# First layer in pairs of row tiles with raw adjacency and degrees partly from natural rows; passage from second to third layer reordered

## What was changed

The products of the first layer go two row tiles at a time (32 pairs). The adjacency is split without scale, its low part overwriting the raw tile in place (AL over A); the scale `dis` of the row moves to the features, which are scaled and split by chunk. All four chunks of features are multiplied by W ahead of the first product. Degrees of chunks 0 and 1 are still column sums, now added on VectorE alone in 128 x 1024 pieces; those of chunks 2 and 3 come from natural rows of `adj`, loaded in addition (eight rows of 1 MB) and summed on ScalarE with an accumulator. The loads, the early transposes for the second layer and the order on each engine follow that. At the passage from the second to the third layer the four low parts leave GpSimd for VectorE, and the orders of ScalarE and VectorE are changed; TensorE's is not.

```diff
+        with ExitStack() as lay:
+            XW = sb(lay, "XW", [P, NT, D])
+            AL0 = sb(lay, "AL0", [P, NT, CW], F32R)
...
+            AL = [AL0] + [sb(lay, f"AL{c}", [P, NT, CW], F32R) for c in range(1, NC)]
+        with ExitStack() as lay:
             A = [ring] + [sb(lay, f"A{c}", [P, NT, CW]) for c in range(1, NC)]
-            MH = sb(lay, "MH0", [P, SLOTS0, CW], F32R)
-            ML = sb(lay, "ML0", [P, SLOTS0, CW], F32R)
+            MH = sb(lay, "MH0", [P, PAIRS0, 2, CW], F32R)
             TT = sb(lay, "TT0", [P, 2, CW])
             W0T = sb(lay, "W0T_sb", [P, DK, D])
...
+        pairs0 = [(UJ * q + 2 * i, c) for q, c in order for i in range(UJ // 2)]
+        last_pair = {c: max(n for n, p in enumerate(pairs0) if p[1] == c) for c in range(NC)}
+        first_use = {c: min(n for n, p in enumerate(pairs0) if p[0] >= c * TC) for c in range(NC)}
+
+        turned_after = (28, 30, 31)
+        rows_summed_after = {4: 8, 6: 9, 7: 10, 8: 11, 14: 12, 15: 13, 16: 14, 17: 15}
...
+        def natural_slot(t):
+
+            return A[NC - 1][:, NT - UJ:NT, :] if t % 2 == 0 else ring[:, 0:UJ, :]
+
...
+            def load_natural(t):
+
+                if t % 2:
+                    sp.wait_ge(done0, 2)
+                else:
+                    sp.wait_ge(xw_out, 2 * NC)
+                    sp.wait_ge(wlr_out, 1)
+                if t >= 10:
+                    sp.wait_ge(nat_summed, t - 9)
+                sp.dma_start(natural_slot(t).rearrange("p r n -> p (r n)"), adj_rows[t, :, :])\
+                    .then_inc(nat_loaded[t % 2], 16)
+
...
+            load_x(0)
+            sp.dma_start(W0T[:, :, :], weight("W0T")).then_inc(w0_loaded, 16)
+            load_unit(0, 0)
+            load_x(1)
+            load_unit(0, 1)
+            load_x(2)
+            load_unit(0, 2)
+            load_unit(0, 3)
+            load_x(3)
             for q in range(NU):
                 load_unit(1, q)
-            for q in range(NU):
+            load_natural(8)
+            load_unit(2, 0)
+            load_natural(9)
+            load_unit(2, 1)
+            load_natural(10)
+            load_natural(11)
+            load_unit(2, 2)
+            load_unit(2, 3)
+            load_unit(3, 0)
+            load_unit(3, 1)
+            load_unit(3, 2)
+            for t in range(12, NT):
+                load_natural(t)
+            sp.wait_ge(nat_summed, 7)
+            load_unit(3, NU - 1)
...
+                act.activation(MH[:, n % PAIRS0, :, :], A[c][:, t:t + 2, :], ACT.Copy).then_inc(high0, 1)
+
+            def scale_features(c):
+
+                act.wait_ge(dis_ready, c + 1)
+                act.wait_ge(xw_copied, 2 * c + 2)
+                for t in chunk_tiles(c):
+                    act.activation(UH[:, t, :], raw_features(t), ACT.Copy,
+                                   scale=dis[:, t:t + 1]).then_inc(scaled_high, 1)
+
+            def sum_natural(t):
+
+                act.wait_ge(nat_loaded[t % 2], 16 * ((t - 8) // 2 + 1))
+                row = natural_slot(t).rearrange("p r n -> p (r n)")
+                act.activation(row, row, ACT.Copy, accum_out=deg[:, t:t + 1]).then_inc(nat_summed, 1)
 
             transform(0)
             transform(1)
-            for n in range(len(products0)):
-                for c in (2, 3):
-                    if n == transformed_after[c] + AHEAD:
-                        transform(c)
-                if n - 4 in turned_after[:2]:
-                    for i in range(DK):
-                        job_high(act, DK * turned_after.index(n - 4) + i)
+            transform(2)
+            high(0)
+            high(1)
+            transform(3)
+            scale_features(0)
+            high(2)
+            high(3)
+            for n in range(PAIRS0, len(pairs0)):
                 high(n)
-            for i in range(DK):
-                job_high(act, 2 * DK + i)
+                if n in rows_summed_after:
+                    sum_natural(rows_summed_after[n])
+                for c in range(1, NC):
+                    if n == first_use[c] + 1:
+                        scale_features(c)
+            for n in range(DK * (NC - 1)):
+                job_high(act, n)
 
...
+            pe.wait_ge(made, 4)
             pe.wait_ge(w0_loaded, 16)
+            turn_x(0)
             transform(0)
+            turn_x(1)
             transform(1)
+            turn_x(2)
+            transform(2)
+            turn_x(3)
             degrees(0)
+            transform(3)
+            attention_vectors()
             pe.wait_ge(zeros_made, 1)
-            for n in range(len(products0)):
+            pe.wait_ge(features0, 2)
+            for n in range(len(pairs0)):
                 product(n)
+                if n == 2:
+                    degrees(1)
                 if n in turned_after:
                     for i in range(DK):
                         prepare_job(pe, DK * turned_after.index(n) + i)
-                for c in (2, 3):
-                    if n == transformed_after[c]:
-                        transform(c)
-                for c in range(1, NC):
-                    if n == degrees_after[c]:
-                        degrees(c)
 
...
+            def natural_columns(c):
+
+                t = slice(TC * c, TC * c + TC)
+                v.wait_ge(nat_summed, TC * (c - 1))
+                v.tensor_scalar(dis[:, t], deg[:, t], EPS_DEG, None, ALU.add).then_inc(deg_read, 1)
+
...
+            def split_features(c):
+
+                for t in chunk_tiles(c):
+                    v.wait_ge(scaled_high, t + 1)
+                    v.scalar_tensor_tensor(out=UL[:, t, :], in0=raw_features(t), scalar=dis[:, t:t + 1],
+                                           in1=UH[:, t, :].bitcast(F32), op0=ALU.mult,
+                                           op1=ALU.subtract).then_inc(features0, 1)
 
             def low(n):
-                t, c = products0[n]
+                t, c = pairs0[n]
                 v.wait_ge(high0, n + 1)
-                v.scalar_tensor_tensor(out=ML[:, n % SLOTS0, :], in0=A[c][:, t, :], scalar=dis[:, t:t + 1],
-                                       in1=MH[:, n % SLOTS0, :].bitcast(F32), op0=ALU.mult,
-                                       op1=ALU.subtract).then_inc(low0, 1)
+                a = A[c][:, t:t + 2, :]
+                v.tensor_tensor(AL[c][:, t:t + 2, :], a, MH[:, n % PAIRS0, :, :].bitcast(F32),
+                                ALU.subtract).then_inc(low0, 1)
 
...
+            add_degrees(0, 0)
+            add_degrees(0, 1)
+            add_degrees(0, 2)
+            low(0)
+            low(1)
+            add_degrees(0, 3)
             sum_degrees(0)
             degree_columns(0)
-            transform(1)
-
-            adds = {}
-            for c, start, gap in ((1, 1, 2), (2, 9, 2), (3, 20, 2)):
-                for q in range(NU):
-                    adds[start + gap * q] = (c, q)
-            for n in range(len(products0)):
-                for c in (2, 3):
-                    if n == transformed_after[c] + AHEAD:
-                        transform(c)
-                if n in adds:
-                    add_degrees(v, *adds[n], 0, deg_even)
+            v.wait_ge(gw_loaded, 32)
+            for k in range(2 * DK):
+                v.tensor_scalar(avec[:, k * P:k * P + P], ones[:, :], asa[:, k:k + 1], None,
+                                ALU.mult).then_inc(avec_made, 1)
+            split_features(0)
+            add_degrees(1, 0)
+            low(2)
+            low(3)
+            add_degrees(1, 1)
+            add_degrees(1, 2)
+            v.wait_ge(wlr_out, 1)
+            v.tensor_copy(GW[:, 0:2, :], PS[:, 7, :].rearrange("p (a d) -> p a d", a=2)).then_inc(gw_made, 1)
+            add_degrees(1, 3)
+            sum_degrees(1)
+            low(4)
+            degree_columns(1)
+            low(5)
+            for n in range(PAIRS0 + 2, len(pairs0) + 1):
                 for c in range(1, NC):
-                    if n == degrees_after[c] + 2:
-                        sum_degrees(c)
-                    if n == degrees_after[c] + 3:
-                        degree_columns(c)
-                if n - 5 in turned_after[:2]:
-                    for i in range(DK):
-                        job_low(v, DK * turned_after.index(n - 5) + i)
+                    if n == first_use[c] + 2:
+                        split_features(c)
+                    if c >= 2 and n == first_use[c]:
+                        natural_columns(c)
+                if n == len(pairs0):
+                    break
                 low(n)
...
             v.wait_ge(w1_loaded, 64)
             split_weights(v, Wedge_raw, EdgeH[:, :, :], EdgeL[:, :, :], w1_split)
             split_weights(v, Wsup_raw, SupH[:, :, :], SupL[:, :, :], w1_split)
-            for i in range(DK):
-                job_low(v, 2 * DK + i)
+            for n in range(DK * (NC - 1)):
+                job_low(v, n)
...
-            sum_dots(act, NT - 4)
+            high(NT - 1, 0)
```

(236 more changed lines are left out.)

57 lines of the change are left out of this document (20 added, 37 removed).

## The computation

```python
x = _layernorm(x + _L0_gnn_ref(x, adj, W, b))         # first layer
x = _layernorm(x + _L1_gnn_ref(x, adj, ...))          # second: attention over edges, softmax by row
x = _layernorm(x + _L2_gnn_ref(x, adj, adj, ...))     # third: gated mix of attention and plain sum
x = _layernorm(x + _L3_gnn_ref(x, adj, W, b))         # fourth

def _L0_gnn_ref(x, adj, W, b):
    deg = adj.sum(axis=1)
    dis = (deg + EPS) ** (-0.5)
    a_norm = dis[:, None] * adj * dis[None, :]
    h = a_norm @ x
    return h @ W.T + b

def _L2_gnn_ref(x, adj_a, adj_b, ...):                # adj_a is adj_b here
    type_sum_a = adj_a @ x
    h = x @ W_sa
    scores = (h @ a_sa[0, :Hd])[:, None] + (h @ a_sa[0, Hd:])[None, :]
    e = where(adj_a != 0, exp(-leaky_relu(scores, 0.01)), 0.0)
    x_a = (e / (sum(e, axis=1) + 1e-05)) @ h
    ...
```

## Where the time went without the edit

| | before |
|---|---|
| time, median of three runs | 725.1 us |
| the profiled execution's own time | 726.43 us |
| its span in the profile | 724.6 us |
| TensorE busy with matmuls | 663.5 us (92%) |
| VectorE busy | 604.1 us (83%) |
| ScalarE busy | 373.4 us (52%) |
| GpSimd busy | 194.2 us (27%) |
| chain that ended last, by engine | TensorE 46%, VectorE 26%, issue 5%, ScalarE 2%, GpSimd 2% |

### One profiled run, no edit

The page is one execution under the profiler, slowest core; times in us unless marked ns, Lnnn a source line. Parts: engine busy times, 40 slices in busy tenths (PEclk is TensorE's granted clock), DMA queues, the critical chain, the costliest instruction groups (busy, mean ns, idle before and its releaser), DMA issues.

```text
span 724.6 us, 10577 instructions
## 1 busy us (share of the span) xinstructions
PE 663.5 (92%) x3952; PEld 584.0 (81%) x3952; DVE 604.1 (83%) x1072; ACT 373.4 (52%) x603; POOL 194.2 (27%) x176
## 2 busy tenths in 40 slices
PE   5589899999799999999886979999999999799994
PEld 4479899999799999999864758887887878588883
DVE  3788867989778989999979969899799798876673
ACT  2234334534535656656687589658668425234320
POOL 3753681106003333434285000000000024400000
PEclk9699999999899999999998999999999999899998
DMA  8992004000113131232222222212212163355501
GB/s 296 381 337 81 1 1 161 1 1 1 59 59 117 59 118 66 110 117 102 73 96 88 98 77 87 88 59 89 85 59 88 59 195 117 117 174 175 175 25 34
DMA packets 36482, 74.74 MB, mean 103 GB/s; under 512 B 3024, under 2 KB 9808, under 8 KB 34384
## 3 DMA queue, kind: packets, MB, share of 16 engines
q1 hardware_dynamic: 36432, 74.07, 29.5%
HBM read 71.96 MB, written 2.10 MB: 102 GB/s over the span
## 4 chain that ended last, share of the span: by engine, by line
PE 46%; DVE 26%; issue 5%; ACT 2%; POOL 2%; POOLq 0%; DVEq 0%; ACTq 0%
PE PS L157 13%; PE PS L737 8%; PE PS L1441 8%; PE PS L171 6%; PE PS L708 5%; PE PS L725 3%; DVE EL L1491 2%; DVE EM L1483 2%; DVE Zacc L1555 2%; DVE ring L901 2%; DVE ring L921 2%; PE PS L425 2%; DVE WL L912 2%; DVE stats L185 1%; DVE X L204 1%
## 5 line engine op out<-in xcount | busy, mean ns | idle before, releaser
L198 POOL TENSOR_TENSOR rstd<-rstd,mhalf 128x4 f32<-128x4 f32 x12 | 15.4, 1280 | 335.1 <-DVE rstd L193 335.1
L425 PE MATMUL PS<-UH,MH 128*128 128x256 f32 x256 | 76.1, 297 | 6.0 <-DVE ML L482 6.0
L1152 DVE TENSOR_TENSOR ML<-ring,MH 128x1024 fp32r<-128x1024 f32 x54 | 65.8, 1221 | 18.1 <-ACT MH L1236 17.5
L737 PE MATMUL PS<-UH,WH 128*128 128x256 f32 x256 | 76.2, 298 | 0.8 <-DVE WL L912 0.8
L803 ACT ACTIVATE WH<-PS 128x512 fp32r<-128x512 f32 x64 | 37.8, 593 | 74.9 <-PE PS L725 74.9
L425 PE MATMUL PS<-UH,ML 128*128 128x256 f32 x256 | 74.7, 292 | 0.0
L425 PE MATMUL PS<-UL,MH 128*128 128x256 f32 x256 | 74.6, 292 | 0.0
L737 PE MATMUL PS<-UH,WL 128*128 128x256 f32 x256 | 73.2, 286 | 0.0
L737 PE MATMUL PS<-UL,WH 128*128 128x256 f32 x256 | 73.2, 286 | 0.0
L869 POOL TENSOR_TENSOR row_dots<-X,GW 128x256 f32<-128x256 f32 x64 | 50.6, 821 | 47.5 <-DVE X L946 45.3
L1236 ACT ACTIVATE MH<-ring 128x1024 fp32r<-128x1024 f32 x32 | 33.9, 1060 | 54.5 <-PE PS L1441 45.3
(11 more groups left out here) (190 smaller groups left out, 2016.9 us busy)
## 6 DMA issues: line engine op xcount, KB each, us to landing
ring<-adjT SPq DMA_DIRECT2D x20, 1024.0 KB, 5.1
ring<-adj SPq DMA_DIRECT2D x16, 1024.0 KB, 4.7
ring<-adjT SPq DMA_DIRECT2D x32, 512.0 KB, 3.6
A<-adjT SPq DMA_DIRECT2D x12, 1024.0 KB, 14.3
X<-x SPq DMA_DIRECT2D x4, 512.0 KB, 11.6
out<-X SPq DMA_DIRECT2D x4, 512.0 KB, 5.4
bias<-b SPq DMA_DIRECT2D x3, 128.0 KB, 4.8
A<-W_saT SPq DMA_DIRECT2D x1, 256.0 KB, 3.3
```

The lines of the kernel that those rows point to most:

```text
L425: last = pe.matmul(PS[:, 2 * c + i // 2, (i % 2) * D:(i % 2) * D + D], m[:, n % SLOTS0, cols], u[:, t, :], start=False, stop=(t == NT - 1 ...
L737: last = pe.matmul(PS[:, 6 + t % 2, 0:D], w[:, jt, :], u[:, jt, :], start=(jt == 0 and n == 0), stop=(jt == NT - 1 and n == 2))
L1152: eng.tensor_tensor(ML2[:, h % HS, :, :], raw, MH2[:, h % HS, :, :].bitcast(F32), ALU.subtract).then_inc(half_low, 1)
```

## Measured

New time over old: 1.0042, so close to no change.

The changed kernel takes 726.64 us, the median of 20 runs (725.49 to 732.09), against 724.59 us before (20 runs). The ratio of the means (727.29 and 724.22 us) is 1.0042, with a 95% interval of 1.0023 to 1.0061: slower by about 3 us, or 2 us by the medians. The profiled execution took 731.29 us, one of the longer ones, and its span is 729.5 us.

The account below looks back on a forecast made before the run. TensorE was taken to bound the first layer, from about 32 to about 154 us. The terms summed as 725 - 20 (first layer) + 1.5 (tail) - 4 (passage), about 702 us, range 692 to 714.

Parts of the forecast that it names:

- the passage: Second to third layer: TensorE's 4.8 us wait for one low part, now made earlier, was to give 4 us.
- the first layer's term: First layer: late features move into the start, so products end at 133 instead of 154 us, about 20 us saved.
- the start: Start of the first layer: with late features moved there, the first product should still start near 31 us.
- The tail: From the first layer into the second: gives back 1 to 2 us of the gain, summed as 1.5 us.
- The way to end slower: First layer: second chunk's degrees and queued natural rows each stall TensorE some 12 us, clock falls, 730 us; slower 0.04.

## Looking back

### Why the prediction was wrong

I forecast 702 us, in a range of 692 to 714, as the sum of 20 us less in the first layer, 1.5 us more at its tail and 4 us less at the passage to the third layer. Measured were 726.64 us, by the means 0.42% above the kernel before. The direction was wrong because of the passage, which cost about 11 us instead of giving 4, and the first layer's term was twice too large.

**The passage: the step that failed.** The prediction read the passage by what TensorE waited for before, one low part (4.8 us), saw that the change makes this part earlier, and booked 4 us of gain. The part is indeed made 8.6 us earlier (386.96 instead of 395.52 us). But the prediction did not follow what the reorder put later. The change moves ScalarE's sums of the row products (four activations with accumulator for a tile) behind the third layer's first splits. GpSimd multiplies the next tile's rows into the one buffer that these sums read, so its multiplies of tile 13 wait 21.07 us; the inverse root that normalises tile 14 stands behind them on GpSimd; VectorE waits 11.7 us for the root and TensorE 12.1 us for the features. The time between the second layer's last product and the third layer's first grew from 3.8 to 14.0 us. Later in the passage the late sums hold ScalarE too, which waits 4.19 us for the last multiplies, and TensorE waits 4.2 us for another low part instead of the one that I had priced. That this is the main cause is shown by four runs: the passage's edits alone, on the old first layer, cost 9.9 us (735.52 against 725.6 us) with the same waits; the first layer's edits alone won 10.2 us (715.36 us); in the whole change, GpSimd's inverse roots ahead of its multiplies closed the gap to 2.8 us and gave 719.59 us; and all four sums earlier on ScalarE gave 710.02 us. So the measured outcome is 10 us won in the first layer and 10 to 11 us lost at the passage to the late sums and to the inverse root that stood behind them (726.64 - 715.36 = 11.3).

**The passage's gain was there to be had.** With all four sums moved earlier on ScalarE, about to where they stood before the change, the kernel took 710.02 us, 5.3 us less than with the first layer's edits alone. That is near the 4 us that I booked, and TensorE's wait for a low part of the adjacency is gone in its trace. The low parts moved from GpSimd to VectorE cost nothing that shows there; no run moved them alone.

**The first layer: right mechanism, one term mis-sized.** I put the products at 102 us from first to last, against 122 before (123.3 in the trace, 31.7 to 155.0); they took 102.7 us (41.6 to 144.3), at full clock from 60 to 100 us where it was 0.91. The features made early, GpSimd freed of the degree adds and the eight extra megabytes under the products went as forecast. The mis-sized term is the start: I put the first product near 31 us because TensorE idled half of the first 32 us while the loads ran at 333 GB/s. It started at 41.6 us. VectorE's order has the first two low parts ahead of the last degree adds. Those low parts wait for ScalarE, which first copies the third chunk's features as TensorE makes them (the last copy at 23.71 us). That is 5.29 us idle and 2.36 us of work on VectorE while the last unit of the adjacency was there: with the degree adds put first VectorE takes it at 21.06 us, in the whole change at 27.56. TensorE then waits 6.28 us for the degree sum. With the last degree adds put ahead of the low parts, and nothing else changed, the first product came at 35.6 us and the kernel took 720.28 us. The remaining 4.6 us were not taken apart by a run; in that trace the fourth chunk's features (5.4 us) stand on TensorE between the degree sum and the products.

**The tail.** I expected 1 to 2 us back at the passage into the second layer. The lead was 10.7 us at the last product of the first layer and 10.5 us at the last product of the second, so it cost next to nothing.

**The way to end slower.** I named stalls of some 12 us each at the second chunk's degrees and at the natural rows. The first cost 3.1 us, and from 60 to 100 us, where most of the rows are summed, TensorE did not idle. The loss came from a place where I had counted a gain.

**What stays open.** The time from the third layer's first product to the fourth layer's first was 230.2 us before. In the changed kernel with the first of the four late sums put back it was 232.7 us, and with all four earlier 224.9 us, so late sums lengthen the third layer once the gap is closed. How much of this the whole change pays on top of its gap is not settled: its profiled execution, 4.7 us above its median, shows 235.4 us, but the one with the early degrees and the same passage 230.5 us, and the one with the passage's edits alone 232.0 us.

### What to carry to other kernels

When work is reordered, list for each instruction that moves later who waits for it, through buffers as well as through data: a sum that looks like a side product here freed a buffer, and a half-microsecond inverse root stood behind the engine that wanted this buffer. An engine at 20% busy is on the critical path if one short instruction that others need stands in its order behind one that waits. Test the two halves of a double change apart: here one half was worth 10 us, and the other hid it.

### What the runs showed of the hardware

GpSimd and VectorE slowed each other while both took two inputs from SBUF, the on-chip memory for tiles. In the whole change, GpSimd's four multiplies of a tile took 2.77 us while VectorE idled (370.54 us), but 5.31 us while VectorE made sums and low parts, and VectorE's running sum of 1.22 us took 1.76 us then. While VectorE worked on one input from SBUF and one from PSUM, where TensorE leaves its results, the multiplies took 2.81 us. GpSimd and VectorE of that trace:

```profile
343.30 2.81 POOL L945 TENSOR_TENSOR row_dots<-X,GW 128x256 f32<-128x256 f32 x4 [3.20 <-DVE X L1018]
...
398.00 5.31 POOL L945 TENSOR_TENSOR row_dots<-X,GW 128x256 f32<-128x256 f32 x4 [1.82 <-ACT row_dots L861]
```

```profile
398.61 1.76 DVE L1636 TENSOR_TENSOR Zacc<-Zacc,EM 128x1024 f32<-128x1024 f32 x1
...
407.24 1.22 DVE L1636 TENSOR_TENSOR Zacc<-Zacc,EM 128x1024 f32<-128x1024 f32 x1
```

The Trainium skill, GPSIMD Engine Reference, section "Key points", says that GpSimd shares its SBUF interfaces with VectorE and contends with VectorE instructions that have two inputs in SBUF. This trace agrees: the running sum has two such inputs (Zacc and EM), and its time differs by 0.54 us with and without the multiplies beside it.
